# The seam into the second cross-attention: who masks the first queries, and where the transposes and the first query product stand

## The chip, the cores and the metric

The kernel runs on one core of one Trainium2 chip as one launch. The metric is device time in microseconds (us) of one execution, the median of several runs; lower is better. Five queues of instructions run at the same time and meet only in semaphores: TensorE (PE), VectorE (DVE), ScalarE (ACT), GpSimd (POOL) and SyncE (SP, which issues most transfers).

## The reference, cut to what matters

The model has two layers. Layer 0 is a gated cross-attention followed by a mixture of 8 experts, layer 1 is a second gated cross-attention followed by a mixture-of-heads attention. There are 8 batches of 112 query rows and 375 context rows, all 256 wide.

```python
x = x + tanh(g_xattn[0]) * L0_xattn(ctx, layernorm(x), ...)
x = x + tanh(g_ffn[0])   * L0_ffn(layernorm(x), ...)          # experts; ends in a row-wise division by max|out|
x = x + tanh(g_xattn[1]) * L1_xattn(layernorm(x), ctx, ctx, ...)
x = x + tanh(g_ffn[1])   * L1_ffn(layernorm(x), ...)

# L1_xattn: 16 heads of 16 channels
q, k, v = query @ Wq.T + bq, key @ Wk.T + bk, value @ Wv.T + bv
attn = softmax(q @ k.T / 4)           # per batch and head: 112 x 375
out  = (attn @ v) @ Wo.T + bo
```

The change lies at the seam between the experts and L1_xattn.

## The kernel before

All five programs are written out by hand; each engine runs its own list in order, and semaphores tie them together. The seam has two overlapping jobs.

**Keys and values of all 8 batches.** On TensorE the loop over batches `n` calls `k_products(n)` (12 matmuls: two halves of 6, each operand split into a high and a low part) and `v_products(n)` (18 matmuls), which fill PSUM banks 0 to 3. ScalarE copies them out in the same order: `k_out(n)` (two copies), `v_out(n)` (two copies). Batch 7's values are taken apart: the first third `v_products(7, (0,))` runs ahead of the first attention scores, the other two thirds behind them.

**The rows of x.** On VectorE a loop over batches `b` adds the experts' rows (gathered by GpSimd's indirect transfers), normalizes and takes statistics: nine small instructions per batch. GpSimd turns the statistics of each pair of batches into scale and shift (`pair_rstd`), ScalarE applies them (`rows_norm(t)`), TensorE transposes the result (`rows_T(t)`, two transposes, into bank 4 or 6) and ScalarE copies the transposed rows out (`rowsT_out(t)`). `L1_ROWS = ((), (), (), (0, 1), (), (2, 3), (4, 5), ())` says which rows are normalized in which turn of the loop; they are transposed and copied out one turn later, between the keys and the values of that turn. Rows 6 and 7 come in the first attention steps.

**The first queries.** TensorE's `l1_q(0)` (8 matmuls) makes batch 0's queries in turn 4; VectorE's `l1_q(0, 0)`, standing behind its batch 5, adds the bias and scales them into `qt`, one instruction per channel half `c`. The scores of head `h` need a copy of `qt` in which the other heads' channels are zero: `qm[n % 2]` holds 16 such copies, `qm[0]` in a part of `OT`. For batches 1 to 7 GpSimd makes them (`q_heads(n)`, four products with `headmask`), for batch 0 ScalarE does: `q_heads0(c)`, 8 scaled copies per half, half 0 behind turn 6 of its loop and half 1 behind turn 7, ahead of the first exponential. The semaphore `L1["qe"]` counts one per half.

**The attention.** A step is a batch and a group of 4 heads `v`. TensorE `l1_s(n, v)` makes 4 score blocks into banks 0, 1, 6, 7; VectorE `l1_max` takes the 4 row maxima; ScalarE `l1_exp` takes the 4 exponentials, then other work; TensorE transposes the probabilities (`l1_pt`), both VectorE and ScalarE copy them, and `l1_pv` multiplies by the values. `l1_s(n, v)` waits until the 4 exponentials of the step before are done. The first call, `l1_s(0, 0)`, also waits for `k_out(7)`, for `rowsT_out(5)` (bank 6) and for both halves of the masked queries. In `l1_s` only 32 rows are read for each head:

```python
h, rows = HEADS[4 * v + i], slice(32 * i, 32 * i + 32)
pe.matmul(ps[0:TQ, S_BANKS[i], 0:TK], qm[n % 2][rows, h, :], kT[rows, n, h // 8, :], ...)
```

`HEADS` puts the 8 heads of channel half 0 into groups `v` = 0 and 1 and those of half 1 into groups 2 and 3.

Other work tied to the seam: SP starts the 3 MB load of the last layer's weights (`wqkv`) once VectorE has written the 8th batch of x; ScalarE first reads them in batch 6 of the attention (`w_high`, L945). GpSimd, behind the last `pair_rstd`, spreads the values (`spread(0)`, `spread(1)`) and masks batch 1's queries.

Of the kernel before, what the change touches and what calls it, by code (L numbers as in the profile page):

```python
# [9 lines left out]
ALU = mybir.AluOpType  # L10
ACT = mybir.ActivationFunctionType
# [3 lines left out]
B, TQ, D = 8, 112, 256  # L15
TK = 375
TOK = B * TQ
KC = D // P
# [31 lines left out]
def build(nc, a, out, xs, ys):  # L50
    ctx = ExitStack()
    with ctx:
# [16 lines left out]
        headmask = sb("headmask", [P, 8])  # L69
# [118 lines left out]
        vm, qm = (vm_0, vm_1), (qm_0, qm_1)  # L188
# [81 lines left out]
        s_qt = sem("l1_q_biased")  # L270
# [375 lines left out]
        def _(act):  # L646
# [206 lines left out]
            def ctx_high(n):  # L853
                if n == 0:
                    act.wait_ge(s_near, 16 * NEAR)
                    act.wait_ge(s_wdc, NTILE)
                if n == NEAR:
                    act.wait_ge(s_far, 32)
                src = near[:, n] if n < NEAR else far[:, n - NEAR]
                for c in range(KC):  # L860
                    ins = act.activation(ctx_hi[n][c], src[:, c, :], ACT.Copy)
                ins.then_inc(s_kvhi, 1)
# [6 lines left out]
            def v_out(n):  # L869
                act.wait_ge(s_kv, 4 * n + 3)  # L870
                act.activation(vc[:, n, 0:2, :].rearrange("p j d -> p (j d)"), ps[0:CR, 2, :], ACT.Copy).then_inc(s_kve, 1)
                act.wait_ge(s_kv, 4 * n + 4)
                act.activation(vc[:, n, 2, :], ps[0:CR, 3, 0:D], ACT.Copy).then_inc(s_kve, 1)
# [13 lines left out]
            for n in range(NEAR):  # L887
                ctx_high(n)
            act.activation(simsq[:, :, :], simm[:, :, :], ACT.Square).then_inc(s_gsq, 1)
            def q_heads0(c):  # L890
                act.wait_ge(s_qt, c + 1)
                for h in range(8):
                    ins = act.activation(qm[0][:, 8 * c + h, :], qt[:, c, :], ACT.Copy, scale=headmask[:, h:h + 1])
                ins.then_inc(L1["qe"], 1)

            for n in range(B):
                k_out(n)
                if n < 2:
                    ctx_high(NEAR + n)
                if n:  # L900
                    for t in L1_ROWS[n - 1]:
                        rowsT_out(t)
                if n < B - 1:
                    v_out(n)
                for t in L1_ROWS[n]:
                    rows_norm(t)
                if n == 6:
                    q_heads0(0)
            q_heads0(1)

            def l1_exp(n, h):
                g = n * H1 + h
# [114 lines left out]
        def _(dve):  # L1027
# [63 lines left out]
            def l1_max(n, h):  # L1091
                dve.wait_ge(L1["s"], n * H1 + h + 1)
                dve.tensor_reduce(negmax[0:TQ, h % 4:h % 4 + 1], ps[0:TQ, S_BANKS[h % 4], 0:TK], AX, ALU.max, negate=True)\  # L1093
                   .then_inc(L1["max"], 1)
# [249 lines left out]
            def l1_q(n, p):  # L1344
                dve.wait_ge(L1["q"], (n + 1) * KC)
                if positive(n):
                    dve.wait_ge(L1["qe"], n * KC)
                for c in range(KC):
                    dve.tensor_scalar(qt[:, c, :], ps[:, 5, (2 + c) * P:(2 + c) * P + TQ], b1[:, 0, c:c + 1], 0.25,
                                      ALU.add, ALU.mult).then_inc(s_qt, 1)  # L1350

            for b in range(B):
                dve.wait_ge(s_got[b], 32)
                for k in range(2):
                    link(dve.scalar_tensor_tensor(acc[:, b, :], got[:, 2 * b + k, :], wtop[:, k, b:b + 1], acc[:, b, :],
                                                  ALU.mult, ALU.add))
                link(dve.tensor_reduce(rs1[:, 0, b:b + 1], acc[:, b, :], AX, ALU.max, apply_absolute_value=True))
                link(dve.tensor_scalar(rs1[:, 1, b:b + 1], rs1[:, 0, b:b + 1], 0.1, 1e-6, ALU.mult, ALU.add))
                link(dve.reciprocal(rs1[:, 2, b:b + 1], rs1[:, 1, b:b + 1]))
                link(dve.tensor_scalar(rs1[:, 3, b:b + 1], rs1[:, 2, b:b + 1], 0.1, tgate[0:TQ, 2:3], ALU.mult, ALU.mult))  # L1360
                ins = dve.scalar_tensor_tensor(x[:, b, :], acc[:, b, :], rs1[:, 3, b:b + 1], x[:, b, :], ALU.mult, ALU.add)
                ins.then_inc(s_mnorm, 1)
                dve.wait_ge(s_mnorm, b + 1)
                link(dve.bn_stats(st6[:, b, :], x[:, b, :]))
                ins = dve.bn_aggr(mv[:, b, :], st6[:, b, :])
                if b % 2:
                    ins.then_inc(s_mstat, 1)
                if b == B - 3:
                    l1_q(0, 0)

            def l1_pt(g):
                dve.wait_ge(L1["pt"], g + 1)
# [100 lines left out]
            def l1_step(n, v):  # L1473
                g = n * H1 + 4 * v
                l1_max(n, 4 * v)
                l1_max(n, 4 * v + 1)
                l1_max(n, 4 * v + 2)
                l1_max(n, 4 * v + 3)
                if g:
                    l1_pt(g - 4)  # L1480
                    l1_pt(g - 3)
                if n == 0 and v == 1:
                    l1_q(1, 1)
                if n and v == 0:
                    l1_sums(n - 1)
                if n >= 2 and v == 1:
                    l1_logits(n - 2)
                if n and v == 1:
                    l1_ot(n - 1)
                if n and v == 2:  # L1490
                    l1_rows(n - 1)
                if n + 2 < B and v == 3:
                    l1_q(n + 2, n % 2)
                if n == 4 and v == 0:
                    gate_const()
                for k in GATE_PIECES.get((n, v), ()):
                    gate_piece(k, 0, GA)
# [102 lines left out]
        def _(pe):  # L1600
# [312 lines left out]
            def k_products(n):  # L1913
                pe.wait_ge(s_kvlo, K_LOW + 1)
                if n < B - 1:
                    pe.wait_ge(s_kvhi, K_HIGH + n + 2)
                for k in range(KC):
                    if n:
                        pe.wait_ge(s_kve, 4 * n - 3 + k)
                    for i, (wl, xl_) in enumerate(PARTS):  # L1920
                        if xl_:
                            pe.wait_ge(s_kvlo, K_LOW + n + 2)
                        for c in range(KC):
                            ins = pe.matmul(ps[:, k, 0:TKP], (w1_hi, w1_lo)[wl][:, 0, c, k * P:(k + 1) * P],  # L1924
                                            ctx_low_of(n, c) if xl_ else ctx_hi[n][c],
                                            start=(c == 0 and i == 0), stop=(c == KC - 1 and i == 2))
                    ins.then_inc(s_kv, 1)

            def v_products(n, js=(0, 1, 2)):
                if n == 0:  # L1930
                    pe.wait_ge(s_fill, N_FILL + 2)
                for j in js:
                    if n and j != 1:
                        pe.wait_ge(s_kve, 4 * n - 1 + j // 2)
                    for i, (wl, xl_) in enumerate(PARTS):
                        for c in range(KC):
                            xv = ctx_low_of(n, c) if xl_ else ctx_hi[n][c]
                            ins = pe.matmul(ps[0:CR, 2 + j // 2, (j % 2) * D:(j % 2) * D + D], xv[:, j * CR:(j + 1) * CR],  # L1938
                                            (w1_hi, w1_lo)[wl][:, 1, c, :], start=(c == 0 and i == 0 and j != 1),
                                            stop=(c == KC - 1 and i == 2), skip_group_check=True)  # L1940
                    if j:
                        ins.then_inc(s_kv, 1)
# [24 lines left out]
            pe.wait_ge(s_w1, 64)  # L1967
            for n in range(B):
                k_products(n)
                if n:  # L1970
                    for t in L1_ROWS[n - 1]:
                        rows_T(t)
                if n < B - 1:
                    v_products(n)
                if n == 4:
                    l1_q(0)

            def l1_s(n, v):
                g = n * H1 + 4 * v
                if v == 0:  # L1980
                    pe.wait_ge(L1["qe"], (n + 1) * KC)
                if g:
                    pe.wait_ge(L1["exp"], g)
                for i in range(4):
                    h, rows = HEADS[4 * v + i], slice(32 * i, 32 * i + 32)
                    pe.matmul(ps[0:TQ, S_BANKS[i], 0:TK], qm[n % 2][rows, h, :], kT[rows, n, h // 8, :],  # L1986
                              start=True, stop=True, tile_position=(32 * i, 0)).then_inc(L1["s"], 1)
# [324 lines left out]
```

## Time and profile before

| what | value |
|---|---|
| time, median of 3 runs | 740.6 us (738.53 to 740.93) |
| the profiled execution's own time | 744.17 us |
| its span, first to last instruction | 742.3 us |
| time around the span | 1.9 us |
| TensorE matmuls busy | 711.5 us (96% of the span) |
| VectorE busy | 537.7 us (72%) |
| ScalarE busy | 455.9 us (61%) |
| GpSimd busy | 195.9 us (26%) |
| the seam (last k/v products to first scores) | about 456 to 490 us of the span |

The profile is of one execution. A matmul's busy time is modelled and overlaps its neighbours', so 96% doesn't mean that TensorE runs at its peak; its idle times and the granted clock (1.00 is 2.4 GHz, 0.50 is 1.2 GHz) say more.

### The profile page before, as it was taken

To read this page: it belongs to the slowest core of one execution; us is meant where nothing else is said; L and a number is where in the kernel's file an instruction comes from. 1 tells how busy PE (TensorE), PEld (TensorE's weight loads), DVE (VectorE), ACT (ScalarE), POOL (GpSimd) and SP (SyncE) were. 2 spreads that over 40 slices of the span, in tenths; PEclk is the share of its full clock that TensorE was granted. 3 is DMA by queue.
4 is the path that set the end of the run, shared out by engine and by line. 5 is a ranking of instruction groups with operands and counts; after the bars stand their busy time and mean duration, and the time that the engine had idled before them with its cause. 6 is when DMAs were issued, how large, how long until landed. Compare 5 with 4: busy or idle time off the path is not lost.

```text
span 742.3 us, 16126 instructions
## 1 busy us (share of the span) xinstructions
PE 711.5 (96%) x5674; PEld 594.2 (80%) x5674; DVE 537.7 (72%) x1281; ACT 455.9 (61%) x1234; POOL 195.9 (26%) x319
## 2 busy tenths in 40 slices
PE   9999999999998998999999998798999999899998
PEld 8467777777776787999999998766777667889988
DVE  2788788887686320777787888568888896897754
ACT  3676767766756413677777784787888887112131
POOL 4132320212000053011001207645454547301000
PEclk9999999999999999999999999999999999999999
DMA  5323333432110578477656522510000000000001
GB/s 170 105 82 69 79 95 112 119 87 81 39 45 11 169 232 286 137 255 249 225 214 214 206 85 79 200 49 2 2 3 2 2 2 2 1 1 0 1 7 45
DMA packets 43571, 69.84 MB, mean 94 GB/s; under 512 B 6643, under 2 KB 35068, under 8 KB 43236
## 3 DMA queue, kind: packets, MB, share of 16 engines
q1 hardware_dynamic: 41956, 65.15, 27.6%
q0 software_dynamic: 1536, 3.67, 1.5%
q8 instruction: 46, 0.75, 0.4%
q14 instruction: 33, 0.27, 0.1%
HBM read 52.57 MB, written 8.26 MB: 82 GB/s over the span
## 4 chain that ended last, share of the span: by engine, by line
PE 82%; DVE 7%; ACT 4%; issue 3%; DMA 2%; another core or an unknown queue 1%; POOL 1%; SPq 0%; POOLq 0%; ACTq 0%; DVEq 0%
PE ps L1602 13%; PE ps L1877 10%; PE ps L1894 8%; PE ps L2108 7%; PE ps L1674 5%; PE ps L1671 5%; PE ps L1713 4%; PE ps L1733 4%; PE ps L1986 3%; PE ps L1924 2%; PE ps L1801 2%; PE ps L1938 2%; PE ps L2143 2%; PE ps L1684 2%; PE ps L1607 2%
## 5 line engine op out<-in xcount | busy, mean ns | idle before, releaser
L1602 PE MATMUL ps<-ident,arena 112*122 112x112 f32 (+5 forms) x584 | 81.6, 274 | 5.1 <-ACT rt L918 3.4
L1602 PEld LDWEIGHTS ps<-ident,arena 112*122 112x122 f32 (+5 forms) x584 | 63.6, 154 | 28.6 <-issue 14.5
L1093 DVE TENSOR_REDUCE negmax<-ps 112x1 f32<-112x375 f32 x128 | 61.2, 540 | 30.5 <-PE ps L1986 30.4
L845 ACT ACTIVATE arena_r<-ps,bt 128x128 fp32r<-128x128 f32 x168 | 70.0, 418 | 19.1 <-PE ps L1877 19.1
L1877 PE MATMUL ps<-OT,arena 128*128 128x128 f32 x672 | 78.5, 275 | 0.5 <-issue 0.5
L2108 PE MATMUL ps<-arena_r 128*112 128x384 f32 x384 | 75.8, 345 | 1.9 <-DVE acc L1391 1.0
L1877 PEld LDWEIGHTS ps<-OT,arena 128*128 128x128 f32 x672 | 76.7, 192 | 0.8 <-issue 0.7
L846 ACT ACTIVATE OT<-ps,bt 128x128 f32<-128x128 f32 x168 | 71.1, 425 | 0.0
L2108 PEld LDWEIGHTS ps<-arena_r 128*112 128x112 f32 x384 | 63.8, 175 | 4.0 <-DVE arena L1524 1.2
L1088 DVE TENSOR_REDUCE negmax<-ps 112x1 f32<-112x487 f32 x64 | 39.5, 659 | 19.8 <-PE ps L1713 18.9
L704 ACT ACTIVATE arena<-ps,negmax 112x487 f32<-112x487 f32 x64 | 42.8, 671 | 16.6 <-DVE negmax L1088 16.6
L1524 DVE SCALAR_TENSOR_TENSOR arena<-ps,rw,arena 112x192 f32<-112x192 f32 x112 | 41.5, 412 | 12.1 <-PE ps L2108 10.3
L1894 PE MATMUL ps<-arena_r 128*128 128x256 f32 x226 | 47.4, 288 | 0.0
L1671 PE MATMUL ps<-arena_r 128*128 128x488 f32 x168 | 44.8, 401 | 0.0
L1674 PE MATMUL ps<-arena_r 128*122 128x512 f32 x168 | 43.6, 395 | 0.0
L525 POOL COPY bt<-upb 128x8 f32 x21 | 11.6, 561 | 119.3 <-ACT OT L846 113.0
L918 ACT ACTIVATE arena<-ps,negmax 112x375 f32<-112x375 f32 x64 | 35.8, 572 | 10.3 <-DVE negmax L1093 10.1
L1733 PEld LDWEIGHTS ps<-arena 122*64 122x64 f32 x512 | 25.4, 139 | 18.9 <-issue 18.6
L1894 PE MATMUL ps<-arena_r,OT_r 128*128 128x256 f32 x138 | 38.7, 280 | 0.0
L1674 PEld LDWEIGHTS ps<-arena_r 128*122 128x122 f32 x168 | 30.6, 183 | 7.6
L1894 PEld LDWEIGHTS ps<-arena_r 128*128 128x128 f32 x226 | 36.3, 189 | 0.0
L1713 PE MATMUL ps<-arena 64*112 64x487 f32 x128 | 34.4, 613 | 1.8 <-DVE arena L1084 1.6
(344 smaller groups left out, 1738.8 us busy)
## 6 DMA issues: line engine op xcount, KB each, us to landing
arena<-in_up_w SPq DMA_DIRECT2D x21, 1024.0 KB, 4.8
arena<-in_down_w SPq DMA_DIRECT2D x8, 1024.0 KB
arena<-arena SPq DMA_DIRECT2D x128, 60.9 KB, 2.0
arena<-in_wqkv SPq DMA_DIRECT2D x1, 3072.0 KB, 10.4
arena<-in_ctx SPq DMA_DIRECT2D x8, 375.0 KB
slot_rows<-acc SPq DMA_DIRECT2D x6, 448.0 KB, 3.5
OT<-slot_rows SPq DMA_DIRECT2D x21, 128.0 KB, 2.6
slot_out<-yo SPq DMA_DIRECT2D x21, 128.0 KB, 2.6
```

The lines of the kernel that those rows point to most:

```text
L704: act.activation(probs[:, h % 4, 0:NK0], ps[0:TQ, h % 2, 0:NK0], ACT.Exp, bias=negmax[0:TQ, h % 2:h % 2 + 1], accum_out=rsum[0:TQ, h % 4:h ...
L845: act.activation(he_hi[:, i % 2, m, :], src, ACT.Gelu, bias=bt[:, i % 3, m:m + 1])
L846: act.activation(he[:, i % 2, m, :], src, ACT.Gelu, bias=bt[:, i % 3, m:m + 1]).then_inc(s_egelu, 1)
L1093: dve.tensor_reduce(negmax[0:TQ, h % 4:h % 4 + 1], ps[0:TQ, S_BANKS[h % 4], 0:TK], AX, ALU.max, negate=True)\
L1602: return pe.transpose(dst, src, ident[0:k, 0:k])
L1671: ins = pe.matmul(ps[:, bank, 0:NKP0], wv[:, c, j * P:(j + 1) * P], xv[:, c, :], start=first, stop=last)
L1674: ins = pe.matmul(ps[0:KP0, bank, :], xv[:, c, j * KP0:(j + 1) * KP0], wv[:, c, 512:1024], start=first, stop=last)
L1713: pe.matmul(ps[0:TQ, r, 0:NK0], qh[p][rows, u, :], kr[rows, u, 0:NK0], start=True, stop=True, tile_position=(64 * r, 0)).then_inc(L0["s"], 1)
L1733: ins = pe.matmul(ps[64 * k:64 * k + 64, 4, (h // 2) * TQ:(h // 2 + 1) * TQ], v0[p][:, j, (h + k) * DH0:(h + k + 1) * DH0], pT[:, (g + k) ...
L1877: ins = pe.matmul(ps[:, 2 * (i % 2) + m // 4, (m % 4) * SLOT:(m % 4 + 1) * SLOT], wu[i % 2][:, c, m * P:(m + 1) * P], xgT[:, i % 2, c, :], ...
L1894: ins = pe.matmul(ps[:, 4 + i % 2, 0:D], xv[:, i % 2, m, :], wv, start=(m == 0 and k == 0), stop=(m == FM - 1 and k == 2))
L2108: ins = pe.matmul(ps[0:TQ, g % 4, 0:384], xv[p][:, c, :], wv[:, c, 2 * g:2 * g + 2, :].rearrange("p e n -> p (e n)"), start=(c == 0 and k ...
```

## The change

Four edits:

1. `q_heads0(c)` goes from ScalarE to VectorE, and from 8 copies of 128 rows to two products: rows 0 to 63 for heads 0 to 3 of the half, rows 64 to 127 for heads 4 to 7 (the other rows of those copies are not read). Half 0 stands behind VectorE's batch 6, half 1 behind the four maxima of the first attention step.
2. `rows_T` on TensorE and `rowsT_out` on ScalarE go behind the values of their turn, where they stood between keys and values. Turn 7 has no values in this loop and stays as it was.
3. TensorE's `l1_q(0)` goes from the end of turn 4 to the end of turn 5.
4. `l1_s(n, v)` waits for half 0 of the masked queries ahead of group 0 and for half 1 ahead of group 2; it waited for both ahead of group 0.

```diff
--- before.py
+++ after.py
@@ -887,26 +887,17 @@
             for n in range(NEAR):
                 ctx_high(n)
             act.activation(simsq[:, :, :], simm[:, :, :], ACT.Square).then_inc(s_gsq, 1)
-            def q_heads0(c):
-                act.wait_ge(s_qt, c + 1)
-                for h in range(8):
-                    ins = act.activation(qm[0][:, 8 * c + h, :], qt[:, c, :], ACT.Copy, scale=headmask[:, h:h + 1])
-                ins.then_inc(L1["qe"], 1)
-
             for n in range(B):
                 k_out(n)
                 if n < 2:
                     ctx_high(NEAR + n)
+                if n < B - 1:
+                    v_out(n)
                 if n:
                     for t in L1_ROWS[n - 1]:
                         rowsT_out(t)
-                if n < B - 1:
-                    v_out(n)
                 for t in L1_ROWS[n]:
                     rows_norm(t)
-                if n == 6:
-                    q_heads0(0)
-            q_heads0(1)
 
             def l1_exp(n, h):
                 g = n * H1 + h
@@ -1349,6 +1340,14 @@
                     dve.tensor_scalar(qt[:, c, :], ps[:, 5, (2 + c) * P:(2 + c) * P + TQ], b1[:, 0, c:c + 1], 0.25,
                                       ALU.add, ALU.mult).then_inc(s_qt, 1)
 
+            def q_heads0(c):
+                dve.wait_ge(s_qt, c + 1)
+                for r in (0, 1):
+                    rows = slice(64 * r, 64 * r + 64)
+                    ins = dve.tensor_tensor(qm[0][rows, 8 * c + 4 * r:8 * c + 4 * r + 4, :], bcm(qt[rows, c, :], 4),
+                                            bc(headmask[rows, 4 * r:4 * r + 4], TQ), ALU.mult)
+                ins.then_inc(L1["qe"], 1)
+
             for b in range(B):
                 dve.wait_ge(s_got[b], 32)
                 for k in range(2):
@@ -1367,6 +1366,8 @@
                     ins.then_inc(s_mstat, 1)
                 if b == B - 3:
                     l1_q(0, 0)
+                if b == B - 2:
+                    q_heads0(0)
 
             def l1_pt(g):
                 dve.wait_ge(L1["pt"], g + 1)
@@ -1476,6 +1477,8 @@
                 l1_max(n, 4 * v + 1)
                 l1_max(n, 4 * v + 2)
                 l1_max(n, 4 * v + 3)
+                if g == 0:
+                    q_heads0(1)
                 if g:
                     l1_pt(g - 4)
                     l1_pt(g - 3)
@@ -1967,18 +1970,18 @@
             pe.wait_ge(s_w1, 64)
             for n in range(B):
                 k_products(n)
+                if n < B - 1:
+                    v_products(n)
                 if n:
                     for t in L1_ROWS[n - 1]:
                         rows_T(t)
-                if n < B - 1:
-                    v_products(n)
-                if n == 4:
+                if n == 5:
                     l1_q(0)
 
             def l1_s(n, v):
                 g = n * H1 + 4 * v
-                if v == 0:
-                    pe.wait_ge(L1["qe"], (n + 1) * KC)
+                if v % 2 == 0:
+                    pe.wait_ge(L1["qe"], n * KC + v // 2 + 1)
                 if g:
                     pe.wait_ge(L1["exp"], g)
                 for i in range(4):
```

## Rows read from the trace of the kernel before

**Rows 1.** Chain that ended last, 474 to 492 us: start, us, what.
```profile
475.25 0.97 ACT xn L877 x2
476.23 2.24 ACT OT L893 x8
478.46 0.92 ACT arena L867 x2
479.38 0.48 ACT xnT L882 x2
479.86 2.24 ACT OT L893 x8
482.23 1.24 PE ps L1986 x5
```

**Rows 2.** Stretches: from:to, us, busy PE, PEld, DVE, ACT, POOL, PEclk, DMA share, GB/s.
```profile
458.78:462.40 3.62, 3.62 (x12) 3.62 (x13) 3.31 (x11) 2.77 (x6) 2.86 (x4) 0.54 0.18 50
...
478.00:482.20 4.20, 0.00 (x0) 0.00 (x0) 0.00 (x0) 4.18 (x15) 4.05 (x9) 1.00 0.98 418
482.20:484.50 2.30, 2.27 (x13) 1.33 (x13) 1.00 (x3) 1.61 (x2) 2.02 (x5) 0.58 0.96 411
...
486.46:490.75 4.29, 3.91 (x33) 3.07 (x33) 3.23 (x8) 4.21 (x13) 0.31 (x1) 1.00 0.01 4
```

**Rows 3.** Timeline of PE at the seam: start, length (us), instructions, idle before.
```profile
464.97 1.04 PE L1962 MATMUL ps<-xnT,w 128*128 128x112 f32 x8
465.78 0.59 PE L1924 MATMUL ps<-arena_r,w_hi 128*128 128x376 f32 x2
...
470.07 0.50 PE L1924 MATMUL ps<-arena_r,w_hi 128*128 128x376 f32 x2
...
476.72 0.55 PE L1602 MATMUL ps<-ident,xn 112*128 112x112 f32 x4
...
477.59 0.40 PE L1938 MATMUL ps<-w_hi,arena_r 128*125 128x256 f32 x2
...
486.46 0.90 PE L1986 MATMUL ps<-arena,OT 32*112 32x375 f32 x8 [0.19 <-ACT arena L918]
```

**Rows 4.** Timeline of DVE at the seam, the same columns.
```profile
469.09 0.54 DVE L1349 TENSOR_SCALAR arena<-ps,b 128x112 f32<-128x112 f32 x2
...
475.83 0.18 DVE L1365 BATCH_NORM_AGGREGATE mv<-st 112x2 f32<-112x6 f32 x1
483.50 1.91 DVE L1093 TENSOR_REDUCE negmax<-ps 112x1 f32<-112x375 f32 x4 [7.49 <-PE ps L1986]
487.38 1.91 DVE L1093 TENSOR_REDUCE negmax<-ps 112x1 f32<-112x375 f32 x4 [1.97 <-PE ps L1986]
```

**Rows 5.** Groups of instructions by line: count | busy us, mean ns | idle before.
```profile
L1083 DVE TENSOR_TENSOR arena<-arena,sin_t 128x487 f32<-128x487 f32 x32 | 21.3, 667 | 11.2 <-DMA arena<-arena 10.7
...
L592 POOL TENSOR_TENSOR arena<-arena,headmask 128x448 f32<-128x448 f32 x16 | 14.5, 935 | 9.1 <-DVE arena L1349 9.1
...
L1470 DVE TENSOR_TENSOR OT<-ps,rinvT 128x224 f32<-128x224 f32 x8 | 3.1, 391 | 0.3
```

**Rows 6.** Timeline of ACT: two table loads, and two copies at the seam.
```profile
241.05 1.28 ACT L735 ACT_TABLE_LOAD   x1
242.34 0.21 ACT L735 ACTIVATE rt<-rt 112x8 f32<-112x8 f32 x1
...
458.06 0.57 ACT L867 ACTIVATE arena<-ps,b 128x375 f32<-128x375 f32 x1 [3.17 <-PE ps L1938]
...
474.87 0.39 ACT L873 ACTIVATE arena<-ps 125x256 f32<-125x256 f32 x1
...
482.11 1.28 ACT L918 ACT_TABLE_LOAD   x1
```

**Rows 7.** Timeline of POOL behind the seam.
```profile
490.44 3.61 POOL L592 TENSOR_TENSOR arena<-arena,headmask 128x448 f32<-128x448 f32 x4 [6.23 <-DVE arena L1349]
```

**Rows 8.** Transfers issued, 475 to 488 us: the last weights, KB each, us to landing.
```profile
arena<-in_wqkv SPq DMA_DIRECT2D x1, 3072.0 KB, 10.4
```

## The prediction, made before the changed kernel was run

> **What bounds the kernel now.** I read the chain that ended last first, around the seam. TensorE is in it nearly everywhere, but from 475.25 to 482.23 us the chain leaves TensorE and runs through ScalarE alone: two row normalizations (0.97), the masks of half 0 (2.24), batch 7's two key copies (0.92), two copies of transposed rows (0.48), the masks of half 1 (2.24), then the first scores [rows 1]. The stretches then show what that costs: from 478.00 to 482.20 TensorE has not one matmul, ScalarE is busy 4.18 of 4.20 us, and VectorE has nothing at all; in the 2.30 us behind it TensorE's granted clock is 0.58, its lower level of 1.2 GHz for most of the time, and 1.00 again from 486.46 on [rows 2]. Third, the timelines of TensorE and VectorE, for what else is ready: TensorE's last value products start at 477.59 and run 0.40 us, to 477.99 [rows 3]; VectorE ends its last batch at 475.83 + 0.18 = 476.01 and then waits 7.49 us for scores [rows 4]. So the masks bound the seam, ScalarE is the engine that sets it, and VectorE is idle.
>
> **The change, part by part.**
>
> *The masks leave ScalarE.* This takes 2 x 2.24 = 4.48 us out of the chain [rows 1], but the scores can't start that much earlier, since TensorE and ScalarE's other work are next.
>
> *TensorE's end.* The change adds and drops no product; between 462 and 478 us the order alone changes, so the last values still end at 477.99 as long as nothing in the new order waits. l1_q(0) now needs rows copied out in turn 4 and comes a turn later; they are long there. rows_T of rows 2 and 3, behind the values of turn 6, moves 0.55 us of transposes [rows 3] behind 18 products; its input is normalized in turn 5. I take no new wait.
>
> *ScalarE's end.* Its copy of batch 6's last values starts at 474.87 [rows 6]. In the new order the transposes of rows 2 and 3 (at most 0.55 us [rows 3]) no longer stand in front of those values but behind them, so both together end where the values do now, shortly before 474.9, and ScalarE's copies of these rows (0.48) follow at 474.95: 475.4, against 475.25 now. Then come the normalizations, 0.97: 476.4. Batch 7's second key copy can't start before its product ends, and the transposes behind that product start at 476.72 [rows 3]; I put that copy at 477.0 to 477.45. Row copies 4 and 5 (0.48) end at 477.95, a little later with the tail of the last one: 478.1. So the first scores start at 478.1 in place of 482.23, **4.1 us earlier**, with ScalarE and TensorE almost level.
>
> *The clock.* The empty stretch shrinks from 4.2 us to about 0.1. At the lower clock the first maximum started 483.50 - 482.23 = 1.27 us behind the scores; at full clock, one step later, it is 487.38 - 486.46 = 0.92 [rows 1, 3, 4]. That is **0.35 us** more. The 12 value products behind the first scores also get faster, but are hidden: TensorE waits for exponentials at 486.46 anyhow [rows 3].
>
> *The masks on VectorE.* No row shows this product. Its shape is 64 partitions x 448 elements, two operands spread out. The nearest rows: 667 ns for a product of 487 elements, 391 ns for 224, and 935 ns for the same 448 on GpSimd [rows 5]. Between the first two, 391 + 276 x 224/263 = 0.63 us; I take 0.63, with 0.39 and 0.94 as ends, so 1.25 us for a half (0.8 to 1.9).
>
> *VectorE's new order.* l1_q(0) starts on TensorE not at 464.97 but behind the keys and values of turn 5. In the old order l1_q(0) stands in front of them, 464.97 to 465.78, and they end where turn 6 begins, at 470.07; without its 0.81 us they end at 469.26, and l1_q's last product ends 1.04 us later [rows 3], at 470.30. VectorE, which read it at 469.09 [rows 4], now waits until 470.35: 1.26 us, with batches 6 and 7 behind it. Add 1.25 for the masks of half 0, and its last batch ends at 476.01 + 1.26 + 1.25 = 478.5. The first maximum needs it at 478.1 + 0.92 = 479.0. So both are hidden, with 0.5 us to spare; at the upper price of the mask (1.9) VectorE is free at 479.15 and 0.15 us is lost. Half 0's masks are done at about 475.3, well before 478.1. Half 1's stand behind the four maxima, where VectorE is idle 1.97 us before the next group [rows 4]: 1.25 fits, and so does 1.9.
>
> *The wait of l1_s.* Eight more waits, one a batch, on halves that GpSimd finishes earlier; TensorE has 0.38 us free in such a step [rows 2]. Taken as nothing; without that cover a wait costs what it lacks, at most some hundredths each.
>
> *What gets late.* VectorE's last batch, 2.5 us later, holds back three things. GpSimd's pair_rstd(3), and behind it the spreads: GpSimd ends them at 490.44 - 6.23 = 484.2 now [rows 7] and at 486.7 then, when the attention runs 4.4 us earlier; batch 1's masks, which it starts at 490.44 now, could start at 486.0 and start at 486.7. They take 3.61 us, to 490.3, and their reader is four steps of 4.29 us [rows 2] behind the first scores, at 495.3. SP's weight load (10.4 us [rows 8]) starts 2.5 us later, for a reader in batch 6 of the attention, 24 steps of 4.29 us on. Rows 6 and 7 are normalized on ScalarE behind the first four exponentials, which now end shortly before 486.46 [rows 3] and then before 482.1; VectorE's statistics of 478.5 leave GpSimd 3.6 us for the scales. All three are hidden.
>
> *The table load.* ScalarE loads its exponential table behind its last copy, 1.28 us at 482.11 [rows 6]. From 478.05 on it ends at 479.35, and the first exponential is due behind the first maximum (four take 1.91 us [rows 4]), 479.0 + 0.5 = 479.5. Hidden by 0.15 us, if 1.28 is all it costs. Another switch shows that it is: the load starts at 241.05 and the next activation at 242.34 [rows 6]. The Trainium skill (ScalarE: Activation LUTs, section What ACT_TABLE_LOAD costs) counts a drain of about 1.38 us on top, 2.66 in all. By that the first exponential would start at 480.7, and the sum would be 3.2 us in place of 4.4; the trace doesn't bear it out.
>
> *Sum.* 4.13 + 0.35 = 4.48, less some 0.1 for the tails: **4.4 us**. Each attention step is released by the exponentials of the step before, so the gain travels to the end. The profiled execution goes from 742.3 to 737.9 of span and from 744.17 to 739.8 of time. That execution is 3.6 us above the median of the runs, 740.6; on that median I predict **736.2 us**.
>
> **Rivals.**
>
> A. *Part of the gap stays.* ScalarE's copies or VectorE's last batch come 1 to 2 us later than worked out: a wait in the new order (row copies behind values, the query product behind rows), or masks at GpSimd's price and more. For it: VectorE's spare time is 0.5 us and the table's 0.15, so a slip shows soon. Against: every term is a row of this trace. It gives 2.2 to 3.6 us, 737.0 to 738.4. The table load with a drain, above, belongs here at 3.2 us (737.4); with the trace against it, 0.03 of this case.
>
> B. *No change.* The gap goes, but the gain is given back behind it, at a fixed appointment: the weight load, or GpSimd's masks for batch 1. Against: the load has some 100 us to its reader, and the masks 5 us, as worked out above. Under 2.2 us either way: 738.4 to 742.8.
>
> C. *Slower: an engine runs dry in the first attention steps.* ScalarE once stands 3.17 us before a key copy at 458.06 whose product had ended [rows 6], and TensorE's clock is 0.54 in the 3.62 us that follow [rows 2]. I can't name the cause. At the seam the order of ScalarE's and VectorE's instructions changes, with the weight load (0.98 of the transfer engines [rows 2]) running a little longer into the attention. A stall there hits the chain in full. Its price by these rows is 3.2 us plus the half clock behind it, 3.62/2 = 1.8: 5.0, so time is lost by 0.6, at 741.2. It decides from a stall of 4.4 us on; two of them give 746. Against: nothing like it is seen behind 486.46.
>
> **How the numbers follow.** About 0.3%, 2.2 us, is what a measurement of this kernel can tell from no change. The forecast has 0.64 (735.2 to 737.0), A 0.16, B 0.12, C 0.08, of which the half that is a single stall is no change by that bound. Faster by over 0.3%: 0.64 + 0.16 = 0.80. Within 0.3%: 0.12 + 0.03 = 0.15. Slower: 0.05. The range takes in the forecast with half a us of measurement at its lower end, and A with as much at its upper end: 734.8 to 738.9. B and C, 0.20, stay out.
>
> **What would show it.** Right: no ScalarE masks; the gap between the last early value product and the first scores under 0.5 us, the first scores at about 478; granted clock 1.00 up to 490; VectorE waiting some 1.3 us for the query product, mask products near 0.63 us; half 1's masks in the idle time between the first two groups of maxima; all later steps 4.4 us earlier. Wrong: the first scores released by VectorE's masks or by the row copies after 479; the first exponential right behind a table load; a clock below 1.00 at the seam; or steps behind 490 that win less than the first scores did.

## The result, and the profile after

The change makes the kernel faster, by less than forecast: 737.39 us (median of 18 runs, 736.16 to 738.62) against 739.96 for the kernel before beside it (18 runs, 738.50 to 741.90). The ratio is 0.9968, 95% interval 0.9960 to 0.9976: 2.57 us, where 4.4 were forecast. The forecast time was 736.2, in a range of 734.8 to 738.9.

The profiled execution took 738.25 us, with a span of 736.4. The chain that ended last shows the new shape (start, us, what):

```profile
470.15 0.50 DVE OT L1347
470.67 0.62 DVE OT L1347
...
474.44 0.18 DVE mv L1364
474.62 1.80 DVE negmax L1084 x4
476.42 2.88 DVE OT L1347
479.31 0.62 DVE OT L1347
479.96 0.56 DVE negmax L1084
480.54 0.66 ACT cos_t L909 x2
```

In [rows 1] the chain ran through ScalarE. Now it runs through VectorE from 446.84 to 480.52, with some hundredths between its instructions: its batches, the masks of half 0 (L1347), the last statistics, the first maxima, the masks of half 1, the second maxima. One of the four mask products (64 x 448 each) takes 2.88 us where the others take 0.50 to 0.62.

TensorE's timeline, which answers to [rows 3] (start, us, instructions, idle time before):

```profile
470.97 0.40 PE L1941 MATMUL ps<-w_hi,arena_r 128*125 128x256 f32 x2
471.69 0.90 PE L1989 MATMUL ps<-arena,OT 32*112 32x375 f32 x8 [0.32 <-ACT xnT L882]
...
477.47 0.90 PE L1989 MATMUL ps<-arena,OT 32*112 32x375 f32 x8 [3.26 <-ACT arena L909]
...
483.33 0.90 PE L1989 MATMUL ps<-arena,OT 32*112 32x375 f32 x8
```

The gap of 4.24 us ahead of the first scores is 0.32 us, released by the row copies. A new one of 3.26 us stands ahead of the second scores, which wait for the first exponentials. The reason is in VectorE's timeline, which answers to [rows 4]:

```profile
466.31 0.18 DVE L1364 BATCH_NORM_AGGREGATE mv<-st 112x2 f32<-112x6 f32 x1
466.41 0.55 DVE L1340 TENSOR_SCALAR arena<-ps,b 128x112 f32<-128x112 f32 x2
...
470.07 1.22 DVE L1347 TENSOR_TENSOR OT<-arena,headmask 64x448 f32<-64x448 f32 x2
...
474.54 1.88 DVE L1084 TENSOR_REDUCE negmax<-ps 112x1 f32<-112x375 f32 x4
476.33 3.60 DVE L1347 TENSOR_TENSOR OT<-arena,headmask 64x448 f32<-64x448 f32 x2
479.96 1.91 DVE L1084 TENSOR_REDUCE negmax<-ps 112x1 f32<-112x375 f32 x4
```

VectorE never waits here. It takes the query product right behind its batch (466.41), makes the masks of half 0 in 1.22 us, and starts the first maxima when its last batch ends, at 474.54, though the scores began 2.85 us earlier. Then the masks of half 1 hold it for 3.60 us. GpSimd's timeline of the same time:

```profile
474.70 0.22 POOL L535 TENSOR_SCALAR veps<-mv 112x2 f32<-112x2 f32 x1 [5.65 <-DVE mv L1364]
...
476.26 2.55 POOL L564 TENSOR_TENSOR arena<-arena,bv 125x128 f32<-125x128 f32 x6
478.74 1.39 POOL L615 MEMSET arena<- 125x1536 f32 x1
...
483.14 3.60 POOL L592 TENSOR_TENSOR arena<-arena,headmask 128x448 f32<-128x448 f32 x4 [0.33 <-DVE arena L1340]
```

The slow product (476.42 to 479.30) lies beside the six products of `spread(0)`, the quick one (479.31) beside a memset. ScalarE's table load, and the first exponential behind it:

```profile
471.61 1.28 ACT L909 ACT_TABLE_LOAD   x1
475.09 0.57 ACT L909 ACTIVATE arena<-ps,negmax 112x375 f32<-112x375 f32 x1 [2.20 <-DVE negmax L1084]
```

Last the stretches, which answer to [rows 2]:

```profile
474.20:477.40 3.20, 0.01 (x1) 0.00 (x0) 3.17 (x7) 2.31 (x9) 2.45 (x7) 1.00 0.76 223
477.40:478.20 0.80, 0.73 (x8) 0.29 (x8) 0.80 (x1) 0.80 (x4) 0.80 (x3) 1.00 1.11 476
478.20:481.70 3.50, 3.50 (x20) 3.40 (x17) 3.46 (x6) 2.10 (x7) 3.35 (x7) 0.51 0.99 425
481.70:487.00 5.30, 4.01 (x51) 2.84 (x49) 4.32 (x11) 4.71 (x17) 4.97 (x8) 1.00 0.27 110
```

TensorE stands still up to 477.40, then works; from 478.20 to 481.70 its granted clock is 0.51, the lower level.

### The profile page after: what moved, and what is told of

Read it like the earlier page. It is cut to its first block, busy times and chain, and to the rows that moved or that the text cites. A ratio compares the mean times of both kernels' runs of the same rounds, so it can differ in the third digit from the quotient of the medians.

```text
span 736.4 us, 16122 instructions
## 1 busy us (share of the span) xinstructions
PE 710.7 (97%) x5674; PEld 594.5 (81%) x5674; DVE 542.2 (74%) x1285; ACT 451.9 (61%) x1218; POOL 193.6 (26%) x319
## 4 chain that ended last, share of the span: by engine, by line
PE 80%; DVE 11%; ACT 3%; issue 3%; DMA 1%; POOL 1%; SPq 0%; POOLq 0%; ACTq 0%; DVEq 0%
PE ps L1605 13%; PE ps L1880 10%; PE ps L1897 8%; PE ps L2111 7%; PE ps L1677 5%; PE ps L1674 5%; PE ps L1716 4%; PE ps L1736 4%; PE ps L1989 3%; PE ps L1804 3%; PE ps L1610 2%; PE ps L2146 2%; PE ps L1687 2%; PE ps L1793 2%; PE ps L2024 2%
```

## The experiments

Where did the other 1.8 us go? The theory: the masks carry the gain and the new order nothing; VectorE, with the masks on it, ends its last batch behind the scores, and its masks of half 1 are blocked by GpSimd's spreads. The rivals: it was the order of TensorE's and ScalarE's work (edits 2 and 3) that cost or brought something; the clock's price has only moved; or the profile of before was not a usual execution. Each expectation says in its own words which of them it sets against which. Each ratio is to the kernel before, timed beside it.

Executions start the seam at different times, so all places are counted from the first key product of each profile (439.62 us in the profile of before shown ahead, 436.94 in that of after), in us. "Last early values end" is the end of the last value product ahead of the first scores; "scores" and "maxima" are starts:

| kernel | last early values end | first scores | VectorE's last batch ends | first maxima | second | third |
|---|---|---|---|---|---|---|
| before, profile shown ahead | 38.37 | 42.61 | 36.39 | 43.88 | 47.76 | 52.05 |
| before_again | 36.01 | 40.25 | 36.38 | 41.14 | 45.19 | 49.47 |
| before_third | 36.04 | 40.28 | 36.38 | 41.87 | 46.06 | 50.34 |
| order_only | 34.43 | 39.23 | 36.37 | 40.82 | 45.11 | 49.39 |
| masks_only | 36.03 | 36.13 | 37.67 | 37.59 | 43.01 | 48.61 |
| after | 34.43 | 34.75 | 37.68 | 37.60 | 43.02 | 47.31 |
| after_again | 34.43 | 34.75 | 37.66 | 37.58 | 43.00 | 47.29 |
| spread_later | 34.43 | 34.74 | 37.67 | 37.59 | 41.44 | 46.63 |
| half1_scalar | 34.41 | 34.74 | 37.66 | 37.58 | 41.47 | 46.71 |
| half0_gpsimd | 34.44 | 34.75 | 38.03 | 37.95 | 42.51 | 48.55 |
| shared_masks | 34.42 | 34.75 | 36.37 | 36.29 | 40.20 | 45.47 |
| kept_busy | 34.44 | 34.77 | 36.39 | 36.31 | 40.22 | 44.50 |

**The kernel before, once more: before_again and before_third.** No edit.

> The kernel before, unchanged, profiled once more. If ScalarE's 3.17 us stand in turn 3 (and TensorE's half clock behind it, together some 4 us) belonged to that one execution, it is missing here: span about 738.3 us in place of 742.3, the first scores 4 us nearer to the end of VectorE's last batch, so that VectorE waits some 3.5 us for them and not 7.5. If it belongs to the kernel, the span is 742 again and VectorE waits 7.5 us.

> The kernel before, profiled a third time: as in the second profile, no stall of ScalarE in turn 3, TensorE waiting 1.1 us for the first normalized rows in turn 4, the first scores 40.3 us behind the first key product and VectorE's last batch at 36.4.

738.33 and 741.22 us. Rows of before_again, on ScalarE, TensorE and VectorE:

```profile
455.82 1.09 ACT L877 ACTIVATE xn<-x,nmr,rstd 112x256 f32<-112x256 f32 x2 [2.12 <-POOL nmr L539]
```
```profile
456.47 0.91 PE L1602 MATMUL ps<-ident,xn 112*128 112x112 f32 x4 [1.12 <-ACT xn L877]
...
476.61 0.90 PE L1986 MATMUL ps<-arena,OT 32*112 32x375 f32 x8 [4.24 <-ACT OT L893]
```
```profile
477.50 1.91 DVE L1093 TENSOR_REDUCE negmax<-ps 112x1 f32<-112x375 f32 x4 [4.75 <-PE ps L1986]
```

The stall of 3.17 us [rows 6] on ScalarE is in neither profile. In the profile of before it was the second of two. The value copy just ahead of it had stood as well, though the last product that it needs had ended at 452.36:

```profile
454.51 0.38 ACT L873 ACTIVATE arena<-ps 125x256 f32<-125x256 f32 x1 [2.24 <-PE ps L1924]
```

Without these stalls TensorE and ScalarE are 2.36 us earlier against VectorE (first scores 40.25 instead of 42.61; VectorE's last batch is at 36.4 in all three), and VectorE waits 4.75 us for them, not 7.49 [rows 4]. So VectorE had 2.7 us less room than the profile of before showed (2.0 less in before_third, where it waits 5.49). The expectation had 4 us nearer and a wait of 3.5: it did not have a wait that the stalls had covered. TensorE stands 1.12 us ahead of the transposes of turn 4, for rows that ScalarE could not yet normalize. That the span fell by more than 4 us, to 736.4, has another reason: this execution began the seam 3.26 us sooner (436.36, not 439.62).

The idle time ahead of the first scores is 4.24 us in both, but the clock answers differently: in before_again the scores still run at the full clock (0.89 us to the first maximum), and the next stretch is at the lower level; in before_third the maximum comes 1.59 us behind them. Stretches of before_again:

```profile
476.60:477.40 0.80, 0.79 (x8) 0.29 (x8) 0.00 (x0) 0.80 (x1) 0.80 (x2) 1.00 0.93 399
477.40:480.80 3.40, 3.30 (x20) 2.97 (x20) 1.91 (x4) 3.08 (x11) 3.25 (x7) 0.50 1.00 426
```

**The changed kernel once more: after_again.** No edit.

> The changed kernel, unchanged, beside the next three on one chip: 0.9968 of the kernel before. From the first key product to the third group of maxima 47.3 us, as in its first profile; TensorE's clock at the lower level once behind its idle time of 3.3 us.

737.90 us (7 runs) against 739.83, ratio 0.9966, interval 0.9952 to 0.9979. All six places agree with the first profile within 0.02 us, so the slow half 1 is in both, and the lower clock stands once at the seam in both (here from 480.0 to 483.5).

**One part alone: masks_only and order_only.** The first is the changed kernel with edits 2 and 3 undone (TensorE's part shown, ScalarE's copies likewise):

```diff
                 k_products(n)
-                if n < B - 1:
-                    v_products(n)
                 if n:
                     for t in L1_ROWS[n - 1]:
                         rows_T(t)
-                if n == 5:
+                if n < B - 1:
+                    v_products(n)
+                if n == 4:
                     l1_q(0)
```
The second has edits 1 and 4 undone, so that ScalarE makes the 8 copies per half again (its function and VectorE's are left out here):

```diff
...
+                if n == 6:
+                    q_heads0(0)
+            q_heads0(1)
...
-                if b == B - 2:
-                    q_heads0(0)
...
-                if g == 0:
-                    q_heads0(1)
...
-                if v % 2 == 0:
-                    pe.wait_ge(L1["qe"], n * KC + v // 2 + 1)
+                if v == 0:
+                    pe.wait_ge(L1["qe"], (n + 1) * KC)
```

> Edits 1 and 4 alone: masks on VectorE and the split wait; row transposes and the first query product stand where they stood before. Theory (masks leaving ScalarE carry the whole gain, the order of transposes and query product is worth nothing): 0.9968 of the kernel before, within 0.5 us of the changed kernel. Rival (the new order spares TensorE waits): less gain, 0.998 or more.

> Edits 2 and 3 alone: transposes behind the values, first query product in turn 5, all masks on ScalarE and one wait for both halves as before. Theory (ScalarE's masks set the first scores, so the order ahead of them is hidden): 0.9995 to 1.0005, and 49.5 us from the first key product to the third group of maxima, as in the second profile of the kernel before. Rival (the order itself saves time): the 1.2 us by which the changed kernel beats edits 1 and 4 alone are seen here too, 0.9985.

masks_only: 738.65 us against 739.62, ratio 0.9985, interval 0.9973 to 0.9997. order_only: 738.63 against 739.83, ratio 0.9986, interval 0.9973 to 0.9999. By the medians each is worth about a us, and neither gives what both give; the intervals are wide for that, since that of order_only all but reaches 1 and that of masks_only touches the changed kernel's. That the masks carry the whole gain and the order is worth nothing, the theory of both expectations, falls by the traces: the order ends the early values at 34.43 in place of 36.03, 1.6 us sooner. With the values of turn 4 ahead of its transposes, the wait of 1.12 us is gone, and the four transposes take 0.55 us instead of 0.91. TensorE in order_only:

```profile
457.81 0.55 PE L1602 MATMUL ps<-ident,xn 112*128 112x112 f32 x4
```

At the third maxima order_only is 0.08 us ahead of before_again and 0.95 ahead of before_third. The lower clock at the seam lasts 6.9 us in it and in before_third, and 3.5 in before_again.

In masks_only TensorE has no gap ahead of its first scores, and VectorE is late:

```profile
474.32 0.90 PE L1989 MATMUL ps<-arena,OT 32*112 32x375 f32 x8
...
478.71 0.90 PE L1989 MATMUL ps<-arena,OT 32*112 32x375 f32 x8 [1.86 <-ACT arena L909]
...
485.18 1.61 PE L1989 MATMUL ps<-arena,OT 32*112 32x375 f32 x8
```

Its first and second maxima are at the places of the changed kernel, since VectorE sets them; it loses at the third, where its scores still run at the lower clock (1.61 us for what takes 0.90). In this profile the lower clock lasts 10.3 us, from 480.2 to 490.5. It is not so in all its runs. The mean granted clock of a whole execution is on record for each: 0.991 in this one and one other, 0.993 in five (these seven took 737.95 to 740.11 us), and 0.995 in five, which took 737.46 to 738.07, median 737.78. The changed kernel's 14 runs at 0.995 have a median of 737.39. So of the 1.3 us between the two medians some 0.4 is left at an equal clock. This is an estimate, since the two kernels were timed apart: once the masks are on VectorE, most of what the order brings is that the lower clock lasts less long. The kernel before moves in the same way, from a median of 738.92 us in 13 runs at 0.998 to 740.66 in 20 at 0.993.

**Out of GpSimd's way: spread_later and half1_scalar.** In the first GpSimd starts its spreads only when the masks of half 1 are done. In the second, the masks of half 1 go back to ScalarE as 8 copies, behind its last row copies.

```diff
 spread_later
             def spread(n):
+                if n == 0:
+                    pool.wait_ge(L1["qe"], KC)
                 pool.wait_ge(s_kve, 4 * n + 4)
```
```diff
 half1_scalar
                 for t in L1_ROWS[n]:
                     rows_norm(t)
+            act.wait_ge(s_qt, 2)
+            act.wait_ge(L1["qe"], 1)
+            for h in range(8):
+                ins = act.activation(qm[0][:, 8 + h, :], qt[:, 1, :], ACT.Copy, scale=headmask[:, h:h + 1])
+            ins.then_inc(L1["qe"], 1)
...
-                if g == 0:
-                    q_heads0(1)
```

> The changed kernel, with one more wait: GpSimd starts to spread the values only when both halves of the first masks are done. Theory (GpSimd's products keep VectorE's mask product off the memory port that they share): both products of half 1 take about 0.6 us, the second group of maxima starts 3.9 us behind the first in place of 5.4, and the time falls by 1.5 us against the changed kernel, to 0.9947 of the kernel before. Rival (the product itself is slow on rows 0 to 63 or waits for its input): half 1 still takes 3.6 us, 0.9968.

> The changed kernel, with half 1 masked on ScalarE again (8 copies, 2.24 us) behind its last row copies, where it stands idle for 2.2 us ahead of the first exponential; half 0 stays on VectorE. Both theories on the slow product expect the second group of maxima 3.9 us behind the first. If the table load, pushed back by 2.24 us to end at about 475.1, doesn't hold back the first exponential (475.09 now), the time is that of the kernel with the later spread, 0.9947; if it does, it lies between, at most 0.5 us above.

spread_later: 736.41 us against 739.62, ratio 0.9953, interval 0.9938 to 0.9969. half1_scalar: 736.79, ratio 0.9958, interval 0.9943 to 0.9972. VectorE and GpSimd in spread_later:

```profile
476.29 1.24 DVE L1349 TENSOR_TENSOR OT<-arena,headmask 64x448 f32<-64x448 f32 x2
478.35 1.91 DVE L1086 TENSOR_REDUCE negmax<-ps 112x1 f32<-112x375 f32 x4 [0.81 <-PE ps L1991]
```
```profile
477.62 2.54 POOL L566 TENSOR_TENSOR arena<-arena,bv 125x128 f32<-125x128 f32 x6 [1.34 <-DVE OT L1349]
```

Nothing but the time of the spreads was changed, and the two products of half 1 take 1.24 us in place of 3.60. The weight load runs beside them as before (its transfers keep the DMA engines 85% busy from 476.29 to 477.53). So the overlap with the spreads was the cause. The times alone would not settle it, since both intervals take in the changed kernel's 0.9968. And the step from first to second maxima is 3.85 us, not 5.42. Of these 1.57 us the third maxima keep 0.68: TensorE's idle time of 3.26 us and the lower clock behind it, which the slow product had covered, now set the next step, 5.19 us. half1_scalar says the same without any mask on VectorE at that place. On ScalarE it also answers for the table load:

```profile
470.80 2.34 ACT L904 ACTIVATE OT<-arena,headmask 128x112 f32<-128x112 f32 x8
473.15 1.28 ACT L914 ACT_TABLE_LOAD   x1
474.45 0.57 ACT L914 ACTIVATE arena<-ps,negmax 112x375 f32<-112x375 f32 x1
```

The load starts 0.01 us behind the last copy and the exponential 1.30 us behind the start of the load: nothing comes on top of the 1.28.

**The same contention at another place: half0_gpsimd.** Half 0 on GpSimd, ahead of its last `pair_rstd`; half 1 as in spread_later (that part is left out here).

```diff
...
+            pool.wait_ge(s_qt, 1)
+            for h in (0, 4):
+                ins = pool.tensor_tensor(qm[0][:, h:h + 4, :], qt[:, 0, :].unsqueeze(1).broadcast_to([P, 4, TQ]),
+                                         headmask[:, h:h + 4].unsqueeze(2).broadcast_to([P, 4, TQ]), ALU.mult)
+            ins.then_inc(L1["qe"], 1)
             pair_rstd(3)
...
-                if b == B - 2:
-                    q_heads0(0)
```

> The kernel with the later spread, with half 0 masked on GpSimd (two products of 0.94 us, as for the other batches, all 128 rows) behind its third pair of scales, and not on VectorE; half 1 stays on VectorE. Without a shared port VectorE's last batch would end 1.25 us earlier, at 36.4 us behind the first key product, and the time fall by about 1 us against the later spread. Theory of the port: VectorE's sums of batch 7, which read two operands from the same memory, wait for GpSimd's products, at most 0.9 us, so that the last batch ends at 37.2 and the time is 0.4 us or less below the later spread.

737.09 us against 739.83, ratio 0.9952, interval 0.9936 to 0.9967: no better than spread_later's 0.9953. VectorE and GpSimd:

```profile
468.81 2.13 DVE L1368 SCALAR_TENSOR_TENSOR x<-acc,rs,x 112x256 f32<-112x256 f32 x1
...
473.63 0.48 DVE L1368 SCALAR_TENSOR_TENSOR x<-acc,rs,x 112x256 f32<-112x256 f32 x1
```
```profile
468.84 1.82 POOL L616 TENSOR_TENSOR OT<-arena,headmask 128x448 f32<-128x448 f32 x2
```

An instruction of batch 6 takes 2.13 us beside GpSimd's two products; the same instruction of batch 7, with GpSimd idle, takes 0.48. The 1.65 us lost, where the expectation had at most 0.9, exceed the 1.22 us of masks that VectorE was spared: its last batch ends at 38.03, not 37.67. (The late third maxima, at 48.55, are of a profile in which the lower clock lasted from 477.50 to 484.30 us.)

**Masks where room is: shared_masks.** Only four heads of half 0 are needed for the first scores. ScalarE copies these four; VectorE makes the other four and half 1 behind the first maxima; the second scores wait for them, by a count on the semaphore `s_tanh`; GpSimd's spreads wait as in spread_later.

```diff
                 k_out(n)
...
+                if n == 6:
+                    act.wait_ge(s_qt, 1)
+                    for h in (0, 2, 4, 6):
+                        ins = act.activation(qm[0][:, h, :], qt[:, 0, :], ACT.Copy, scale=headmask[:, h:h + 1])
+                    ins.then_inc(L1["qe"], 1)
...
+                dve.wait_ge(s_qt, 2)
+                half(0, 1, 2).then_inc(s_tanh, 1)
+                dve.wait_ge(L1["qe"], 1)
+                half(1, 0, 1).then_inc(L1["qe"], 1)
...
+                if n == 0 and v == 1:
+                    pe.wait_ge(s_tanh, 2)
```

> The kernel with the later spread, with half 0 taken apart: ScalarE masks only the four heads that the first scores need (4 copies, 1.1 us, behind the keys of turn 6), VectorE the other four and half 1 behind the first four maxima (0.75 and 1.25 us). Theory (VectorE's last batch sets the first maximum, 1.9 us later than TensorE and ScalarE would): that batch ends at 36.4 us and not 37.6 behind the first key product, the first maximum follows at once, TensorE's idle time ahead of the second scores falls to some 2 us and its clock stays up, so that the third group of maxima comes 44.5 us behind the first key product (46.6 with the later spread): 0.9930 to 0.9940. Rival (the first maximum waits for something else, or ScalarE's four copies push back its end by their whole length): 0.9950 as the later spread, or more.

735.18 us against 739.83, ratio 0.9930, interval 0.9916 to 0.9945. VectorE's last batch is back at 36.37, as in before, and the first maxima follow at 36.29 (the ends overlap in the records). The first scores stay at 34.75, so the four copies on ScalarE are covered. What is left is the clock; TensorE's second scores, and the stretch behind them:

```profile
476.27 0.90 PE L2004 MATMUL ps<-arena,OT 32*112 32x375 f32 x8 [2.04 <-ACT arena L916]
```
```profile
477.50:480.90 3.40, 3.40 (x19) 3.40 (x18) 2.97 (x8) 2.58 (x9) 3.40 (x7) 0.50 1.02 431
```

TensorE is idle for 2.04 us ahead of the second scores, then falls to the lower level, and the step takes 5.27 us. So one part of the theory failed: the clock did not stay up, and the third maxima come at 45.47, not 44.5. That the ratio is the expected one all the same is partly luck.

**TensorE kept at work: kept_busy.** shared_masks, with 8 products whose result nobody reads in that idle time.

```diff
             l1_s(0, 0)
             v_products(7, (1, 2))
+            busy(8)
```

> The kernel with the shared masks, with 8 more matmuls of ones by ones (128 x 128, into a bank that is free) on TensorE behind the last value products, where it stands idle for 2.0 us ahead of the second scores; their result is not read. Theory (that idle time drops TensorE's clock to its lower level for the second attention step, which takes 5.27 us in place of 4.28): the clock stays up, the third group of maxima comes 44.5 us behind the first key product and not 45.5, 0.9920 of the kernel before. Rival (the long second step has another cause, such as VectorE or the weight load): 0.9930 or more.

733.59 us (733.31 to 734.90) against 740.07, ratio 0.9920, interval 0.9906 to 0.9933: the fastest version, ahead of both kernels. TensorE's timeline and two stretches:

```profile
473.59 1.95 PE L1623 MATMUL ps<-ones 128*128 128x128 f32 x16
475.80 0.90 PE L2004 MATMUL ps<-arena,OT 32*112 32x375 f32 x8 [0.26 <-ACT arena L916]
...
480.06 0.90 PE L2004 MATMUL ps<-arena,OT 32*112 32x375 f32 x8
```
```profile
474.00:478.00 4.00, 3.74 (x34) 3.04 (x34) 3.88 (x9) 4.00 (x13) 1.72 (x6) 1.00 0.95 384
478.00:482.00 4.00, 3.65 (x40) 2.70 (x43) 3.03 (x9) 3.41 (x11) 3.86 (x9) 1.00 0.84 356
```

The profile counts each of the 8 products as two. The idle time is 0.26 us, the clock stays at 1.00, the second step takes 4.28 us. Against shared_masks that is 0.97 us by the third maxima, for eight products that compute nothing. The other runs bear it out: the mean clock of the whole execution is 1.00 in four of the six (733.31 to 733.73 us) and 0.997 in two (734.68 and 734.90), where the five of shared_masks have 0.998 or 0.995.

## Why the prediction came out as it did

The sign and the range were right, the size was not. 737.39 lies where rival A (part of the gap stays, 737.0 to 738.4, chance 0.16) put it, and the range held because it had been drawn to take A in. Of A's reasons one came, masks dearer than GpSimd's price. VectorE's last batch was too late as well, but not as A had it: it ended at 37.68, sooner than worked out (478.5, which is 38.9 on this count), and the scores started sooner by more (34.75, not 38.5). That 737.4 is also the time A gave for a table load with a drain is chance: no drain showed. How far each place moved, against before_again and before_third (differences of the table):

| place | gain of after, us |
|---|---|
| first scores | 5.50 and 5.53 |
| first maxima | 3.54 and 4.27 |
| second maxima | 2.17 and 3.04 |
| third maxima | 2.16 and 3.03 |
| medians of the runs | 2.57 |

Of the gain at the scores, 1.96 or 1.26 us are lost ahead of the first maxima and 1.37 or 1.23 more ahead of the second; what is left there stays to the end.

- **The masks leave ScalarE, ScalarE's end:** right in kind. In before_again too the chain runs through both masks. The gap closes, the row copies release the scores, as written. The scores gain more than the 4.13 us forecast.
- **TensorE's end:** "I take no new wait" held, but a wait went away that the one profile did not show, and early values end 1.6 us sooner. Alone, the new order measured 0.9986 (order_only).
- **VectorE's new order: the step that failed.** "So both are hidden, with 0.5 us to spare" rested on a profile in which a stall elsewhere had put TensorE 2.36 us late against VectorE. The first scores came 3.7 us sooner than forecast, VectorE's last batch only 1.2. The wait of 1.26 us for the query product did not happen (466.41, right behind the batch). The masks of half 0 were priced well (1.22 for 1.25), yet nothing hides them: scores at 34.75 would allow maxima 0.89 behind them, as in before_again, at 35.64; VectorE's batch lets them start at 37.60. That is 1.96 us lost. shared_masks shows that 1.3 of these are the masks (36.29); the rest is VectorE's batches.
- **The same step, half 1:** "1.25 fits, and so does 1.9" had the place right and the price wrong, 3.60 us. No row of before has such a product beside GpSimd's spreads, and the bounds came from rows in which GpSimd did nothing of the kind. But the trace of before does show the contention, in the experts: one VectorE product takes 2.56 us beside a GpSimd product, and 1.48 elsewhere (rows below). So the price could have been seen ahead. By spread_later it costs 1.58 us at the second maxima, and 0.68 at the third.
- **The clock:** 0.35 us was not a constant of the kernel. The profile of before had it, before_again did not (0.89 from scores to maximum), before_third had 0.70 (1.59). And "1.00 up to 490" was wrong: the idle time moved from the first scores to the second, and the lower clock went along (0.51 from 478.20 to 481.70).
- **The table load:** hidden, as forecast. The first exponential waits 2.20 us for VectorE's maximum behind a load that had ended.
- **What gets late, the wait of l1_s, rival B:** nothing of it showed. Batch 1's masks wait 0.33 us for their input and for nothing else, and the gain at the third maxima is the gain at the second.
- **Rival C:** no stall of that kind stands in any profile of a changed kernel. Those it was built on (3.17 us, and 2.24 just ahead) did not come back in before either; what caused them stays open.
- **The sum:** setting the 4.4 us on the median was the weak place. That execution was 3.6 us above the median, and the stalls that made up 2.4 us of its length were also what made VectorE look idle. The execution was taken as a shifted copy of a median one; it was a different one at the very seam. A slip without weight: half of C's 0.08 is 0.04, and the sum of the chances takes 0.03.

The contention in the profile of before, on VectorE and on GpSimd:

```profile
406.84 1.48 DVE L1287 TENSOR_TENSOR arena_r<-arena,arena_r 128x1280 fp32r<-128x1280 f32 x1
...
420.29 2.56 DVE L1287 TENSOR_TENSOR arena_r<-arena,arena_r 128x1280 fp32r<-128x1280 f32 x1
```
```profile
419.64 1.86 POOL L530 TENSOR_TENSOR w_r<-w,w_hi 128x512 fp32r<-128x512 f32 x1
```

Single profiles still mislead about the sum: the spans of before_again and after are both 736.4 us, because after's profile starts the seam 0.58 us later and falls to the lower clock once more behind the seam (third maxima to end 252.15 us, against 250.57 in before_again). Medians and places counted from one event agree; spans don't.

## What to carry to other kernels

Slack of an engine off the critical path is read from several profiles, at places counted from a common event: one stall on another engine makes it look larger than it is. Work given to VectorE is checked against what GpSimd runs at that very time, not only against VectorE's idle time; the longest instance of an operation in the trace, not its mean, shows what such a meeting costs. And where a gap in TensorE's work is closed, look where the next one opens: that is where the lower clock goes.

## What the hardware showed that was not expected

- **GpSimd's products hold up VectorE's, where both read SBUF.** 0.62 us became 2.88 beside six GpSimd products, 0.48 became 2.13 beside two, and in before 1.48 became 2.56 beside one; beside a memset the mask product took 0.62. GpSimd lost nothing: its six took 2.55 us there and 2.54 in spread_later. The Trainium skill (SBUF — State Buffer, section SBUF: two separate sides) states an exclusive lock for this, between a VectorE operation with two SBUF inputs and a GpSimd operation that reads SBUF, held for the whole instruction. The traces agree that one engine waits, and show it for longer: VectorE's product ended 0.49 us behind the last of the six, so nearly all of its own 0.62 us came behind an unbroken run of 2.55 us.
- **The clock after an idle time.** At the seam, idle times of 1.86 us and more were followed by 3.4 to 10.3 us at the lower level, in some profiles only after the scores behind the gap had still run at full clock; with 0.26 us in kept_busy, and behind the 1.12 us in before_again, there was none. The same idle time of 4.24 us cost the scores nothing, 0.38 and 0.70 us in the three profiles of before. Why it falls at once in some executions and later in others stays open.
- **Stalls of ScalarE in one execution alone,** 2.24 and 3.17 us before copies whose input was ready, which shifted one engine against another and so the whole reading of the seam.
